# A dynamic 3x3 convolution in fp32r on one core: another set of rows and columns for the matmuls to contract over

### What is the reference?

```python
B, CIN, COUT, H, W, K, KS = (8, 32, 32, 512, 512, 4, 3)          # everything fp32
pooled = x.mean(axis=(2, 3))                                      # per sample, per channel
att = softmax(pooled @ w_att.T + b_att, axis=1)                   # 8 x 4
k_comb = einsum('bk,koiuv->boiuv', att, kernels)                  # one 3x3 kernel for each sample
out = vmap(conv 3x3, padding SAME)(x, k_comb)
mean, var = out.mean(axis=(0, 2, 3)), out.var(axis=(0, 2, 3))     # over all samples
out = relu((out - mean) * gamma * rsqrt(var + 1e-5) + beta)
```

### What was edited?

The 128 partitions now hold 2 rows x 2 column parities x 32 channels. Four ScalarE copies of 64 partitions per tile (`spread_rows`) bring the loaded rows into this order, in rows of 257 numbers. VectorE then makes four arrays from them: the head, the same head one column further, the rest, and the rest one column further, each as rows of 256 numbers without padding. The four taps are (row window, column shift); a matmul reads two whole adjacent rows. Tile rows of both slots lie behind one another, and row 16 is copied to row 0 for every second tile. The loads bring each row once (8 DMAs per tile instead of 10), tile 0's rows are loaded before the rest of the first channel sums, and the weights' blocks are made to match. The sums of products and their number are those of before.

```diff
-        head = sb("head", [P, 2, WIN + 1, ROW], F32R)
-        rest = sb("rest", [P, 2, WIN + 1, ROW], F32R)
+        spread_x = sb("spread_x", [P, 2, WIN, X + 1])
+        head = sb("head", [P, 2, 2 * WIN + 1, X], F32R)
+        rest = sb("rest", [P, 2, 2 * WIN + 1, X], F32R)
...
+            load_x(0, 0, 0)
 
             with sp.Fori(1, CI // 4) as u:
...
+        def spread_of(slot, h, f):
+
+            to = spread_x[f * HALF:(f + 1) * HALF, slot, QUARTER_ROWS * h:QUARTER_ROWS * (h + 1), f:f + X]
+            return to, column_halves(x_tile[h * HALF:(h + 1) * HALF, slot, :, :])[:, f, :, :]
...
-            def split_head(b, t, slot):
-
+            def spread_rows(b, t, slot):
...
                 act.wait_ge(x_loaded[slot], x_count(b, t, slot))
-                nc.scalar.activation(split_view(head, slot), x_view(slot), ACT.Copy).then_inc(head_ready, 1)
+                for h in range(2):
+                    for f in range(2):
+                        to, of = spread_of(slot, h, f)
+                        last = nc.scalar.activation(to, of, ACT.Copy)
+                last.then_inc(x_spread, 1)
...
-            def copy_head(n, slot):
-
-                act.wait_ge(head_ready, n + 1)
-                to, of = lower_of_odd(head, slot)
-                nc.scalar.activation(to, of, ACT.Copy).then_inc(odd_head_low_ready, 1)
...
-                nc.vector.tensor_tensor(split_view(rest, slot), x_view(slot), split_view(head, slot).bitcast(F32),
-                                        ALU.subtract).then_inc(rest_ready, 1)
...
+            def split_tile(b, t, slot):
...
+                if slot == 0 and not (fixed(n) and n == 0):
+                    dve.wait_ge(first_bank_done, n)
+                if slot == 1 and (not fixed(n) or n >= 2):
+                    dve.wait_ge(pair_done, PAIRS * (n - 1))
+                if first:
+                    subtract = split_top()
+                elif slot == 0:
+                    dve.wait_ge(rest_ready, n)
+                    for part in (head, rest):
+                        nc.vector.tensor_copy(part[:, :, 0, :], part[:, :, 2 * WIN, :].bitcast(F32))
+                plain, shifted = (spread_x[:, slot, :, a:a + X] for a in range(2))
+                nc.vector.tensor_copy(head[:, 0, rows, :], plain)
+                nc.vector.tensor_copy(head[:, 1, rows, :], shifted).then_inc(head_ready, 1)
...
                 dve.wait_ge(head_ready, n + 1)
+                nc.vector.tensor_tensor(rest[:, 0, rows, :], plain, head[:, 0, rows, :].bitcast(F32),
+                                        ALU.subtract).then_inc(rest_unshifted, 1)
+                nc.vector.tensor_tensor(rest[:, 1, rows, X - 1:X], shifted[:, :, X - 1:X], head[:, 1, rows, X - 1:X].bitcast(F32),
+                                        ALU.subtract)
+                dve.wait_ge(rest_unshifted, n + 1)
+                nc.vector.tensor_copy(rest[:, 1, rows, 0:X - 1], rest[:, 0, rows, 1:X].bitcast(F32)).then_inc(rest_ready, 1)
...
-                            at = (ODD - 1, 0, ODD, 1)[s]
+                            row = WIN * slot + 2 * bank + s // 2
                             last = nc.tensor.matmul(ps[:, 4 * slot + bank, :], w[:, s, :],
-                                                    part[:, slot, 2 * bank:2 * bank + 2, at:at + X],
+                                                    part[:, s % 2, row:row + 2, :].rearrange("p w c -> p (w c)"),
                                                     start=(i == 0 and s == 0), stop=(i == 2 and s == TAPS - 1))
```

More of the change, by code:

```diff
@@ L109, in dynamic_conv_batchnorm_relu, with early_only @@
         out_half += [flat_x[:, 0:UNIT // 2]]
-        early_half = {(0, 0): arena[:, 2:4, :].rearrange("p s x -> p (s x)"), (0, 1): flat_x[:, 0:UNIT // 2]}
+        early_half = {(0, 0): arena[:, 2:4, :], (0, 1): by_row(flat_x)}
         for unit, tensor in ((3, head), (4, rest)):
             for half in range(2):
-                early_half[unit, half] = tensor[:, half, :, :].rearrange("p w c -> p (w c)").bitcast(F32)[:, 0:UNIT // 2]
+                early_half[unit, half] = rows_in(tensor, WIN * half, WIN * (half + 1))
         k_raw = ahead[:, 0, 0:CI * KS * KS].rearrange("p (i u v) -> p i u v", i=CI, u=KS)
-        k_rows = ahead[:, 0, FLAT:FLAT + 2 * KS * P].rearrange("p (r v g i) -> p r v g i", r=2, v=KS, g=G)
-        ident = ahead[:, 0, 2 * FLAT:2 * FLAT + P]
-        ones = sb("ones", [P, P])
+        PADDED = KS + 2
+        k_pad = ahead[:, 0, FLAT:FLAT + PADDED * PADDED * CI].rearrange("p (v u i) -> p v u i", v=PADDED, u=PADDED)
+        k_rows = ahead[:, 0, 3 * FLAT:3 * FLAT + 4 * PADDED * 2 * CI].rearrange("p (n v u i) -> p n v u i", n=4, v=PADDED, u=2)
+        in_ahead = [2 * FLAT]
+        def early_only(size):
+            in_ahead[0] += size
+            return ahead[:, 0, in_ahead[0] - size:in_ahead[0]]
+        ident = early_only(P)
+        ones = early_only(P)
+        w_sum = early_only(TAPS * P)
+        watt = early_only(K * CI).rearrange("p (k i) -> p k i", k=K)
+        prod = early_only(K * CI).rearrange("p (k i) -> p k i", k=K)
+        spread_top = early_only(X + 1)
         same_channel = sb("same_channel", [P, CO, G])
-        zeros = sb("zeros", [CI, W])
         sums = sb("sums", [P, CI])
@@ L199, in dynamic_conv_batchnorm_relu @@
         normalised = sem("normalised")
+        WEIGHT_BLOCKS = [(d, a, ro, fo) for d in range(2) for a in range(2) for ro in range(2) for fo in range(2)]
         ATT_STEPS = 4
@@ L264, in load_x, with rows @@
             def load_x(b, t, slot):
[L267 to L271, removed]
+                bottom = fixed(t) and t == TILES - 1
+                def rows(h, r, v0, v1):
+                    at = h * HALF + r * CI
+                    dst = x_tile[at:at + CI, slot, v0:v1, :]
+                    if bottom and h == 1 and r == 1 and v0 == QUARTER_ROWS - 1:
                         src = zeros[:, :].unsqueeze(1)
                     else:
-                        at = 2 * WIN * t + 4 * v0 - (4 if g == 0 else 0)
-                        src = x[bass.ds(b, 1), :, bass.ds(at, 4 * (v1 - v0)), :]
-                        src = src.rearrange("b c (v o) x -> (b c) v o x", o=4)[:, :, (g - 1) % 4, :]
+                        top_row = 2 * WIN * t + WIN * h + 2 * v0 + 2 * r
+                        src = x[bass.ds(b, 1), :, bass.ds(top_row, 2 * (v1 - v0)), :]
+                        src = src.rearrange("b c (v o) x -> (b c) v o x", o=2)[:, :, 1 - r, :]
                     sp.dma_start(dst, src).then_inc(x_loaded[slot], 16)
[L279 to L283, removed]
-                        else:
-                            rows(g, v, v + 2)
-                for g in (0, 1):
-                    rows(g, LOADED - 1, LOADED)
+                if fixed(t) and t == 0:
+                    src = x[bass.ds(b, 1), :, 0:1, :].rearrange("b c v x -> (b c) (v x)")
+                    sp.dma_start(x_top[CI:2 * CI, :], src).then_inc(top_loaded, 16)
+                for v in range(0, QUARTER_ROWS, 2):
+                    for h, r in ((0, 0), (1, 0), (0, 1), (1, 1)):
+                        if bottom and h == 1 and r == 1:
+                            rows(h, r, *((0, 3) if v == 0 else (3, 4)))
+                        else:
+                            rows(h, r, v, v + 2)
+            load_x(0, 0, 0)
             with sp.Fori(1, CI // 4) as u:
@@ L316, in read_half @@
                 for c in range(QUAD) if only is None else [only]:
-                    dst = early_half[n, half][c:P:QUAD, :].rearrange("p (q x) -> p q x", q=G)
-                    sp.dma_start(dst, src[c, half, :, :, :]).then_inc(half_loaded[n, half], 16)
+                    dst = early_half[n, half][c:P:QUAD, :, :].rearrange("p r (f x) -> p r f x", f=2)
+                    for r in range(2):
+                        sp.dma_start(dst[:, r, :, :], src[c, half, :, 2 * r:2 * r + 2, :]).then_inc(half_loaded[n, half], 16)
             def tile(b, t, slot, channels):
@@ L323, in tile @@
                 if fixed(n) and n == 0:
-                    sp.wait_ge(zeros_set, 2)
+                    return
+                if fixed(n) and n == 2:
+                    sp.wait_ge(first_spread, 1)
+                if not fixed(n) or n >= 3:
+                    sp.wait_ge(x_spread, n - 2)
+                load_x(b, t, slot)
                 if fixed(n) and n == 1:
                     sp.wait_ge(last_summed, 1)
-                if not fixed(n) or n >= 2:
-                    sp.wait_ge(rest_ready, n - 1)
-                load_x(b, t, slot)
                 if fixed(b) and b == B - 1:
@@ L358, in last_sample @@
                         sp.wait_ge(w_sum_chain, W_SUM_STEPS * B)
+                        sp.wait_ge(w_head_ready, B)
+                        sp.wait_ge(w_rest_ready, B)
+                        sp.wait_ge(rest_ready, TILES * (B - 1) + 1)
                         for i in range(2):
@@ L416, in _, with column_halves, top_spread_of, x_count @@
```

(167 more changed lines are left out.)

84 lines of the change are left out of this document (28 added, 56 removed).

### What does the profiler show before the change?

The page is one execution under the profiler, slowest core; times in us unless marked ns, Lnnn a source line. Parts: engine busy times, 40 slices in busy tenths (PEclk is TensorE's granted clock), DMA queues, the critical chain, the costliest instruction groups (busy, mean ns, idle before and its releaser), DMA issues.

```text
span 4180.3 us, 43713 instructions
## 1 busy us (share of the span) xinstructions
PE 2868.8 (69%) x12370; PEld 2313.7 (55%) x12370; DVE 2378.7 (57%) x2240; ACT 2706.8 (65%) x1825; POOL 4.5 (0%) x14
## 2 busy tenths in 40 slices
PE   1999999999999999999999999999200000000000
PEld 1788888888888888888888888888200000000000
DVE  2778878888888788788788888887200000000000
ACT  7777777777777777777777777555544444444444
POOL 0000000000000000000000000000000000000000
PEclk9999999999999999999999999999655555555555
DMA  9988888898898889889888887865899999999999
GB/s 378 311 294 296 290 296 294 277 311 292 285 304 291 296 277 307 296 276 307 297 293 289 299 291 256 283 213 203 368 428 429 429 429 429 429 429 428 430 428 413
DMA packets 318270, 1376.52 MB, mean 329 GB/s; under 512 B 53408, under 2 KB 53664, under 8 KB 205216
## 3 DMA queue, kind: packets, MB, share of 16 engines
q1 hardware_dynamic: 261792, 839.05, 58.0%
q10 hardware_dynamic: 56448, 537.14, 32.4%
HBM read 838.06 MB, written 536.87 MB: 329 GB/s over the span
## 4 chain that ended last, share of the span: by engine, by line
PE 68%; DMA 13%; another core or an unknown queue 10%; ACT 7%; SPq 1%; ACTq 0%; issue 0%; DVE 0%; DVEq 0%
PE ps L913 67%; DMA out_dram<-arena 6%; ACT arena L604 4%; DMA out_dram<-x_tile 4%; ACT x_tile L604 2%; DMA arena<-in_x_dram 2%; DMA head<-raw_conv 1%; SPq L392 1%; ACTq L611 0%; ACT arena L440 0%; DMA x_tile<-in_x_dram 0%; DMA raw_conv<-arena 0%; PE ps L879 0%; ACT head L457 0%
## 5 line engine op out<-in xcount | busy, mean ns | idle before, releaser
L913 PE MATMUL ps<-head,w_head 128*128 128x512 f32 x4080 | 1113.0, 394 | 1.0 <-DVE head L703 0.6
L913 PE MATMUL ps<-rest,w_head 128*128 128x512 f32 x4080 | 1112.9, 394 | 0.6 <-DVE rest L710 0.6
L913 PE MATMUL ps<-head,w_rest 128*128 128x512 f32 x4080 | 1112.0, 394 | 0.0
L696 DVE TENSOR_TENSOR rest<-x_tile,head 128x2560 fp32r<-128x2560 f32 x256 | 723.2, 2825 | 455.4 <-ACT head L457 454.0
L482 ACT ACTIVATE arena<-ps 128x1024 f32<-128x1024 f32 x512 | 520.2, 1017 | 547.1 <-PE ps L913 546.9
L913 PEld LDWEIGHTS ps<-rest,w_head 128*128 128x128 f32 x4080 | 763.8, 188 | 187.1 <-DVE rest L710 6.3
L913 PEld LDWEIGHTS ps<-head,w_head 128*128 128x128 f32 x4080 | 763.8, 188 | 184.8 <-issue 4.4
L913 PEld LDWEIGHTS ps<-head,w_rest 128*128 128x128 f32 x4080 | 764.8, 187 | 181.7
L457 ACT ACTIVATE head<-x_tile 128x2560 fp32r<-128x2560 f32 x256 | 643.7, 2515 | 192.6 <-ACT arena L482 164.6
L715 DVE BATCH_NORM_STATS2 stats<-arena 128x512 f32 (+1 forms) x1024 | 633.1, 681 | 10.5 <-ACT arena L482 2.8
L440 ACT ACTIVATE arena<-arena 128x2048 f32<-128x2048 f32 x255 | 488.7, 1917 | 27.8 <-DMA arena<-in_x_dram 22.7
(11 more groups left out here) (91 smaller groups left out, 227.3 us busy)
## 6 DMA issues: line engine op xcount, KB each, us to landing
arena<-in_x_dram SPq DMA_DIRECT2D x256, 1024.0 KB, 7.8
raw_conv<-arena ACTq DMA_DIRECT2D x256, 1024.0 KB, 5.9
x_tile<-in_x_dram SPq DMA_DIRECT2D x2040, 128.0 KB, 2.6
out_dram<-arena ACTq DMA_DIRECT2D x82, 2048.0 KB, 14.5
ahead<-raw_conv SPq DMA_DIRECT2D x30, 4096.0 KB, 69.1
out_dram<-x_tile ACTq DMA_DIRECT2D x41, 2048.0 KB, 14.6
head<-raw_conv SPq DMA_DIRECT2D x14, 4096.0 KB, 69.1
rest<-raw_conv SPq DMA_DIRECT2D x14, 4096.0 KB, 69.0
```

The lines of the kernel that those rows point to most:

```text
L696: nc.vector.tensor_tensor(split_view(rest, slot), x_view(slot), split_view(head, slot).bitcast(F32), ALU.subtract).then_inc(rest_ready, 1)
L913: last = nc.tensor.matmul(ps[:, 4 * slot + bank, :], w[:, s, :], part[:, slot, 2 * bank:2 * bank + 2, at:at + X], start=(i == 0 and s == 0 ...
```

### What were the times without the change?

| what | before |
|---|---|
| median of 3 runs | 4181.06 us |
| the profiled execution, its own time | 4182.08 us |
| its span | 4180.3 us |
| busy share of the span: PE, PEld, DVE, ACT | 69%, 55%, 57%, 65% |
| chain that ended last: PE line 913 | 67% |
| chain: PE in all, DMA, ACT | 68%, 13%, 7% |
| first matmul of tile 0, end of the last tile's matmuls | 93.69 us, about 2954 us |
| DMA moved | 1376.52 MB, mean 329 GB/s |

### What was predicted before the run?

TensorE was taken to bound the changed stage, at one matmul per 232.1 ns. 12,288 matmuls x 2.4 ns were to save 29 us, and tile 0's earlier loads to lose 2 us: 4154 us, range 4020 to 4200.

### Did it help?

Run time went up by 1.3%.

The kernel after the change takes 4236.44 us (median of 4 runs, 4236.02 to 4237.73), against 4180.68 us before in the same comparison: a ratio of 1.0134, with a 95% interval of 1.0116 to 1.0152. It is slower by 55.8 us, although its matmuls are cheaper.

A forecast was written before the change was run, and what follows sets the result against it.

The forecast's parts named there:

- The step that failed: TensorE bounds the changed stage, 499.96 of 500 us busy; time moves only by matmul cost or another engine taking over.
- the comparison of busy time per tile: Tiles' 11.1 us: VectorE's 9.1 us of work stays about even, ScalarE's 8.4 us becomes at worst 9.9.
- neither binds: Per tile, neither VectorE nor ScalarE was to take over the bound from TensorE.
- the second run: Tiles' matmuls: reading two runs of columns instead of one costs some 2.4 ns each, 29 us over 12,288 matmuls.
- The other tail: Tiles' matmuls: the second run causes the 18.8 ns excess; at 216 ns per matmul about 3985 us; no separate chance given.
- The feared slower side: VectorE's three copies take 2.3 us instead of 1.2, some 12.2 us per tile; about 4430 us; no separate chance given.
- The start: Kernel start: tile 0's loads now stand ahead of the channel sums, put at 2 us lost.
- the forecast's sum: Tiles' matmuls: 232.1 ns is 213.3 for 512 columns plus 18.8, most of which seems to belong to each matmul.

### Why was the prediction wrong?

The prediction was 4154 us, between 4020 and 4200, with a chance of 0.60 for faster. The kernel took 4236.4 us, against 4180.7 before.

- **The main cause, which the prediction did not have: loads that come too late at the start of each sample.** The change lets ScalarE spread rows two tiles ahead, where it had made the head one tile ahead. The load queue kept its order, in which the rows of a sample's fourth and fifth tile stand behind channel loads that wait for ScalarE's own sums. ScalarE then waited for rows for 149.0 us in all, up to 11.7 us at a time (27.8 us before, 3.1 at most), and TensorE for up to 9.9 us, once in each sample but the last; behind each of these stops some ten matmuls were 427 ns apart, the spacing of the 1.2 GHz level (granted clock 0.52 behind the stop that was read). With nothing but those loads put first, the kernel took 4133.2 us instead of 4236.4: the late loads cost 103 us.
- **The step that failed** was that the time could move only by what one matmul costs or if another engine took over the bound, and then the comparison of busy time per tile: VectorE about even, ScalarE at worst 9.9 us of the 11.1 that a tile takes, "neither binds". As shares this held (VectorE was busy for 387 and ScalarE for 376 us of 500), and it did not matter. A share per tile doesn't tell when work is asked for; the change moved a request one tile earlier, and no sum of durations shows that. What had to be read was the load queue beside ScalarE's order in the first four tiles of a sample.
- **The matmuls got cheaper by more than forecast, and for another reason.** The forecast took 2.4 ns off each for the second run, 29 us. Measured were 5.3 ns (232.09 to 226.75), 65.6 us. But in the new layout matmuls that read two separate whole rows kept 226.7 ns, and a single run of 512 from 16 numbers inside a row cost 228.9 ns: it is the place of the runs, not their number. That the whole 5.3 ns come from the place is argued, as no run moved the place alone from the old layout to the new. The trace of the kernel before already spoke for it: its matmuls from columns 0 and 272 are followed by the next after 229.9 ns on average, those from columns 271 and 1 after 234.3 ns. The forecast had taken the 2.4 ns from a comparison of 256-column with 512-column matmuls, which both read from these same columns, so that it could not show what the place costs.
- **The other tail** was that the second run caused all of the 18.8 ns by which a matmul's 232.1 exceed 512 columns at 2.4 GHz (213.3 ns), so that some 216 ns would be left. It fell: with a single run 13.4 ns of the 18.8 remain. The Trainium skill, page "TensorE: Matmul & The Clock Gate", section "Back-to-back issue gap", gives N / 2.4 + 2.5 ns for the isolated gap of a warm engine, by estimate 215.8 ns at 512 columns, and about 131 ns for a sustained stream; no kernel here averaged below 226.7 ns at 512 columns, so the traces differ from both, and the measurement decides.
- **The feared slower side**, VectorE's copies at 2.3 us each, so that VectorE would bind and the time be about 4430 us, did not occur: copies shifted by a column, or from rows of 257, took 1221 to 1224 ns for 2048 numbers, as the unshifted 64-partition ones had (1221 ns). The Trainium skill, page "VectorE: DVE Perf Modes", section "What auto-detection actually checks", names one source and a destination in SBUF with outermost dimensions both even or equal as what a doubled rate needs, and no shift; this trace agrees, with 1221 ns for the shifted copy against 2292 ns for the subtraction, which has two sources.
- **The start** was put at 2 us lost and cost 5.0: tile 0's rows are loaded ahead of the fifth channel, and ScalarE waited 4.84 us for that one.

The sum closes with the loads put first: 4180.7 us before, less 65.6 for the matmuls, plus 4.7 for the later first matmul, plus 12.8 for longer gaps between matmuls (14.6 us against 1.8) gives 4132.6, and 4133.2 was measured.

### What carries over to other kernels?

When a change makes an engine prefetch further ahead, go through the queue that feeds it: a load that was early enough may stand behind one that waits for the same engine. Look for this at the irregular places (first tiles of a sample, a doubled load), since means per tile hide it and the slices of the page show it only as small dips. Before paying for a new layout of a matmul's moving data, separate the number of runs from where they start: here two whole rows were as cheap as one run.

### What did the runs show of the hardware?

Among matmuls of the same shape and type the spacing depends on where the moving data lies: 226.7 ns for runs that begin with a row of 256 numbers, 228.9 ns for one that begins 16 numbers later, 231.0 to 233.3 ns on average for reads inside rows of 544 numbers, all at granted clock 1.00. What in the address decides it is open: no run varied it alone in small steps. It is no fixed price of a start either: where all four taps read the same run from 16 numbers inside a row, a third of the distances were 225 or 226 ns and most of the others 229 to 232. At the lower clock nothing is left over: the 89 distances near 427 ns average 426.7, which is 512 columns at 1.2 GHz, while 226.7 ns at granted clock 1.00 are 13.4 more than 512 columns at 2.4 GHz. So what is left over is no fixed time of each matmul, as the forecast's sum had taken it. ScalarE's copies of 64 partitions x 1024 with a step of two in their source took 1143 ns, against 1020 ns for 128 x 1024 out of PSUM; whether the step or the source makes the difference, no run separated.
